# Order of VectorE's work at the end of a step: the first output rows' sum and statistics, and the last attention rows' normalisation

## The edit

`norm2(f, 0)`, the sum and the statistics of the first output rows, is put ahead of `normalise1(b, 3)`; before it stood between `normalise1(b, 3)` and `low_x1(b, 3)`. No instruction is added or taken away.

```diff
                     low(f, 1, 4 + c)
                     if att:
                         norm1(b, c)
+                norm2(f, 0)
                 if att:
                     normalise1(b, C - 1)
-                norm2(f, 0)
-                if att:
                     low_x1(b, C - 1)
                 for c in range(1, C):
                     norm2(f, c)
```

## The computation

```python
q, k, v = proj(Wq), proj(Wk), proj(Wv)          # 16 heads of 16
qf, kf = softplus(q) + 1e-6, softplus(k) + 1e-6
kv += outer(kt, vt); z += kt                    # running over the rows
out = (qt @ kv) / (qt . z + 1e-6)
x = layernorm(x + out @ Wo.T)
h = concat([x, -x])
h = relu(s0 * (h @ sign(k0))) * 2               # 1024 features
h = relu(s1 * (h @ sign(k1))) * 2               # 1024 features
x = layernorm(x + s2 * (h @ sign(k2)))          # 256 features
```

## Where the time went without the edit

| | before |
|---|---|
| time, median of 3 | 1117.96 us |
| time of the profiled execution | 1117.43 us |
| its span in the trace | 1115.6 us |
| PE (TensorE matmul) busy | 1096.8 us, 98% |
| DVE (VectorE) busy | 766.7 us, 69% |
| ACT (ScalarE) busy | 457.1 us, 41% |
| POOL (GpSimd) busy | 206.4 us, 18% |

### Its profile

How to read it: one execution, slowest core, us unless ns; L and a number is a source line. 1 busy time by engine, 2 the same in 40 slices (tenths; PEclk the granted TensorE clock), 3 DMA queues, 4 the chain that set the end, 5 groups by cost and what they waited for, 6 DMA issues and landing times.

```text
span 1115.6 us, 21526 instructions
## 1 busy us (share of the span) xinstructions
PE 1096.8 (98%) x7885; PEld 651.8 (58%) x7885; DVE 766.7 (69%) x1374; ACT 457.1 (41%) x808; POOL 206.4 (18%) x461
## 2 busy tenths in 40 slices
PE   8899999999999999999999999999999999999998
PEld 4456556565565656656565565655656556565654
DVE  6767678576776767767666775767857677676752
ACT  6751805417153261623617145180541715326131
POOL 2511202122030210302113021120212203021011
PEclk9999999999999999999999999999999999999999
DMA  5111202011020210201112021120201102020010
GB/s 173 34 34 34 57 14 56 19 47 43 14 56 19 56 33 24 65 5 52 33 28 62 5 53 32 33 56 14 56 19 46 43 14 56 19 56 14 9 29 19
DMA packets 86302, 42.74 MB, mean 38 GB/s; under 512 B 62864, under 2 KB 82192, under 8 KB 86288
## 3 DMA queue, kind: packets, MB, share of 16 engines
q1 hardware_dynamic: 86288, 42.56, 14.3%
HBM read 19.86 MB, written 8.39 MB: 25 GB/s over the span
## 4 chain that ended last, share of the span: by engine, by line
issue 67%; PE 16%; POOL 10%; DVE 5%; ACT 1%; POOLq 1%; DVEq 0%; ACTq 0%
PE ffn_ps L495 5%; PE att_ps L342 4%; POOL zc L1098 3%; POOL rs L1112 3%; PE ffn_ps L479 2%; PE s_ps L351 2%; POOL z_low L1103 2%; POOL rs L1109 1%; DVE zc L876 1%; DVE kf L870 1%; DVE qf L870 1%; DVE y L947 1%; POOL s_sb L1144 0%; PE att_ps L514 0%; PE ffn_ps L509 0%
## 5 line engine op out<-in xcount | busy, mean ns | idle before, releaser
L479 PE MATMUL ffn_ps<-h,w 128*128 128x512 f16 x2048 | 472.5, 379 | 0.0
L479 PEld LDWEIGHTS ffn_ps<-h,w 128*128 128x128 f16 x2048 | 193.1, 98 | 235.2 <-issue 22.0
L938 DVE SCALAR_TENSOR_TENSOR h<-ffn_ps,h 128x512 f16<-128x512 f32 x192 | 128.3, 682 | 138.0 <-ACT h L722 135.1
L722 ACT ACTIVATE h<-ffn_ps 128x512 f16<-128x512 f32 x192 | 109.8, 589 | 235.7 <-PE ffn_ps L479 235.1
L883 DVE TENSOR_TENSOR s_sb<-s_ps,causal 128x1024 f32<-128x1024 f32 x120 | 143.8, 1219 | 26.2 <-PE s_ps L388 26.2
L704 ACT ACTIVATE x1p<-x 128x256 f16<-128x256 f32 x64 | 26.6, 416 | 312.8 <-DVE x L923 312.8
L1109 POOL TENSOR_TENSOR rs<-mv,consts 128x1 f32<-128x1 f32 x64 | 12.5, 196 | 637.8 <-DVE mv L909 637.8
L495 PE MATMUL ffn_ps<-w,h 128*128 128x256 f16 x1024 | 117.1, 273 | 3.4 <-DVE y L947 3.4
L890 DVE RECIPROCAL den<-den 128x256 f32<-128x256 f32 x64 | 111.7, 1745 | 7.2 <-ACT den L694 7.2
L495 PEld LDWEIGHTS ffn_ps<-w,h 128*128 128x128 f16 x1024 | 98.9, 98 | 21.0 <-DVE y L947 7.6
L896 DVE TENSOR_TENSOR attn<-att_ps,den 128x256 f32<-128x256 f32 x64 | 27.2, 425 | 78.0 <-PE att_ps L441 77.9
(11 more groups left out here) (87 smaller groups left out, 1298.1 us busy)
## 6 DMA issues: line engine op xcount, KB each, us to landing
xt_sb<-x_t_dram SPq DMA_DIRECT2D x32, 256.0 KB, 2.7
x_sb<-x_dram SPq DMA_DIRECT2D x64, 128.0 KB, 2.0
out_dram<-y SPq DMA_DIRECT2D x64, 128.0 KB, 1.7
h<-k_dram SPq DMA_DIRECT2D x1, 1024.0 KB, 8.7
x1t<-x1p SPq DMA_TRANSPOSE x64, 2.6
h<-k_dram SPq DMA_DIRECT2D x1, 512.0 KB, 4.6
kt_half<-k_half SPq DMA_TRANSPOSE x30, 2.8
wk<-wk_t_dram SPq DMA_DIRECT2D x2, 128.0 KB, 2.2
```

The source lines that it names most:

```text
L479: mm = pe.matmul(ps[:], w1[:, d, m * P:(m + 1) * P], h1[:, h, d, :], start=(d == 0 and h == 0), stop=(d == FT - 1 and h == 1))
L722: act.activation(to[:, 0, m, :], of, ACT.Relu).then_inc(high_ready.sem, 1)
L938: dve.scalar_tensor_tensor(out=to[:, 1, m, :], in0=of, scalar=0.0, in1=to[:, 0, m, :], op0=ALU.max, op1=ALU.subtract).then_inc(low_ready.s ...
```

## Forecast, written ahead of the run

TensorE, busy for 98% of the span, was taken to bound the kernel. Removing its wait for the first output sum, 15 x 0.37 = 5.6 us with nothing added, gave 1112.4 us, between 1110.8 and 1115.4 us.

## Measured

The kernel needs nearly the same time, 0.48% less.

| | before | after |
|---|---|---|
| time, median | 1118.01 us (6 runs, 1117.43 to 1118.19) | 1112.30 us (6 runs, 1111.56 to 1114.65) |
| time of the profiled execution | 1117.43 us | 1114.65 us |
| its span | 1115.6 us | 1112.8 us |
| VectorE busy | 766.7 us | 768.1 us |

The ratio of the times is 0.9952, with a 95% interval of 0.9939 to 0.9965: 5.7 us less, about half a per cent. No engine has less work; the change took waiting away.

The account below looks back on a forecast made before the run.

Parts of the forecast that it names:

- The main cause: In each of 15 loop steps, TensorE's third output chunk waits for VectorE's first output sum; the wait should vanish.
- The size of the gain: Third output chunk starts 3.89 us after the first where 3.52 are needed: 0.37 us a step, 5.6 us in all.
- When the sum could start: VectorE's first output sum can start about 2.01 us after the first output matmul, just when VectorE goes idle.
- What was given back: On VectorE, normalisation some 0.3 us late; second output sum slightly earlier, about 0.25 us to spare before the fourth chunk.
- The transposed attention rows: Rows TensorE needs come hardly later; TensorE had waited 0.2 us for them in the whole run.
- The strongest way to the other side: Second sum held behind ScalarE wait, fourth chunk stalls over 0.37 us; 0.1 us more a step gives 1119.5 us; slower: 0.03.

Follow-up runs that it names:

- the sum alone ahead: Against the kernel before, only the first output rows' sum goes ahead of the last attention rows' normalisation, its statistics staying behind: 1112.53 us, ratio 0.9948.

## Looking back

### Why the prediction was right

**The main cause.** Before, TensorE, busy for 98% of the span, stopped at this place once in each of the 15 loop steps. Its third output chunk needs the PSUM bank that VectorE's first output sum frees, and this sum stood in VectorE's queue behind the normalisation of the attention rows, which waits for GpSimd's inverse deviation. VectorE did nothing for 0.93 us while the sum could have run. With the sum moved ahead of that wait, TensorE's four chunks run through without a gap, and the kernel takes 1112.30 us instead of 1118.01. That it is the bank, and not VectorE's order in itself, is shown by the kernel with the old order and two more banks, so that the third and fourth chunks wait for no bank: 1112.78 us, where the kernel before, run beside it, took 1118.54. That it is the wait for GpSimd is shown by making that wait 0.52 us longer, with one more power on GpSimd in each step: in the old order the kernel takes 1126.27 us, in the new one 1113.35.

**The size of the gain.** The prediction took 0.37 us a step and 5.6 us in all, from the distance of two chunks with the stop (3.89 us) and without it (3.52 us). Measured were 5.7 us between the medians and 5.8 us between the first and last output matmul of the traces, 0.39 us a step. The term was a little too small, because the 3.52 us came from the kernel's last step, where the weight loads have a short wait of their own:

```profile
1104.66 5.35 PEld L495 LDWEIGHTS ffn_ps<-w,h 128*128 128x128 f16 x50 [0.17 <-DVE h L938]
```

In the loop 64 matmuls without a stop take 7.15 us instead of the last step's 7.21, and two chunks are 3.49 us apart. The wait of the weight loads, 7.6 us in the page, was not the price: part of it hides behind matmuls still running. The distances between the starts of the matmuls gave the right size; the idle time of the loads would have given almost 2 us too much.

The Trainium skill, on its page "TensorE: Matmul & The Clock Gate", section "Back-to-back issue gap", gives N / 2.4 + 2.5 ns at the full clock as the isolated gap of a matmul of N columns, and says that streams of weight loads and matmuls depart from it; for 256 columns the formula gives 109 ns, an estimate by that page. Here a stream with one weight load for each matmul keeps the formula's distance: the 64 matmuls in 7.15 us, with the last lasting 0.27 us, are 109 ns apart.

**When the sum could start.** The forecast was 2.01 us after the first output matmul, just when VectorE goes idle. It was 1.99 us (517.44 less 515.45), directly behind the statistics of the attention rows.

**What was given back.** The forecast put the normalisation 0.3 us later and the second sum earlier than before. Counted from the first output matmul of the step, the normalisation came at 3.13 us instead of 2.95, 0.18 us later, so this term was a little too large: sum and statistics took 1.14 us (517.44 to 518.58), where 1.2 was estimated. The second sum came at 4.41 us instead of 4.80, where 4.51 was forecast, and ended at 4.89 us. The forecast's 0.25 us to spare were counted up to the fourth chunk's matmuls, which start at 5.24 us (48 x 0.1092). But its first weight load starts earlier, at 5.13 us in the trace, and needs the bank as well; with GpSimd made slower it began 0.05 us after the sum had ended (518.82 to 518.87). So about 0.2 us were to spare (5.13 less 4.89 less 0.05). Had the sum ended as late as forecast, at 5.01 us, less than 0.1 us would have been left. The margin is real and small: when GpSimd was made 0.52 us slower, it was used up and the loads waited 0.18 us a step.

**The transposed attention rows.** They were held to come hardly later. They came earlier: counted from the first output matmul, VectorE starts on their low half at 4.06 us after the change (519.51 less 515.45) and at 4.49 us before (519.13 less 514.64):

```profile
519.13 0.39 DVE L929 SCALAR_TENSOR_TENSOR x1p<-x,x1p 128x256 f16<-128x256 f32 x1
```

The new wait of 0.48 us for ScalarE is shorter than the sum and the statistics that had stood there. TensorE's wait of 0.2 us for the rows is not in the trace after, but that is no effect of the change: it stood at 49.91 us, in the opening, long before the first output matmul at 105.6 us, and with the sum alone ahead it was there again.

**The strongest way to the other side**, a fourth chunk stalled behind the second sum by more than the gain, did not come about, because of that margin. Even with the margin used up by one more power on GpSimd in each step, 4.7 of the 5.8 us remained.

### What to carry to other kernels

In the queue of an engine, an instruction that frees a buffer for the bottleneck should not stand behind a wait that has nothing to do with it. To find such a place, take the bottleneck's longest wait for another engine, look at what stood ahead of the releasing instruction in that engine's queue, and see whether the engine was idle there; then price it by the distance between the starts of the bottleneck's instructions, with and without the stop, times the number of steps. Check the next release as well, since the work put behind may now be late for it: here 0.2 us were left.

### What was not expected of the hardware

The profiled execution after took 1114.65 us, the longest of its six. Three windows of its opening: the window and its length, the busy us of PE, PEld, DVE, ACT and POOL, the granted clock, the DMA share, GB/s:

```profile
43.00:44.00 1.00, 0.81 (x4) 0.68 (x4) 0.44 (x2) 0.53 (x2) 0.00 (x0) 1.00 0.00 0
44.00:45.00 1.00, 0.48 (x3) 0.12 (x1) 0.56 (x2) 1.00 (x1) 0.00 (x0) 0.54 0.00 0
45.00:50.00 5.00, 5.00 (x6) 2.07 (x7) 2.45 (x7) 2.91 (x11) 0.83 (x2) 0.50 0.36 79
```

At 45 to 50 us TensorE was granted half of its clock, 1.2 GHz instead of 2.4, although it was busy throughout; before the clock fell, it had worked with gaps (8.29 of the 10 us from 30 to 40 us). The kernel before worked with such gaps too (7.96 of the same 10 us) and kept its full clock. The same eight matmuls of the first loop step in the timelines before and after:

```profile
44.34 3.70 PE L342 MATMUL att_ps<-xt_sb,wk 128*128 128x512 f32 x8 [0.52 <-DVE x L916]
```

```profile
44.89 6.68 PE L342 MATMUL att_ps<-xt_sb,wk 128*128 128x512 f32 x8 [0.52 <-DVE x L916]
```

This cost 2.98 us in that execution, and it hides part of the gain in the spans (1115.6 to 1112.8). It does not belong to the change. The opening's program is the same. Two of the six executions after the change have a mean granted clock of 1.000, and they took 1111.56 and 1111.80 us; of the seven executions of the kernel before that ran beside the experiments, five have a mean of 0.997. The trace of the old order with a slower GpSimd shows such a dip, shorter and somewhat earlier, where TensorE often waits for other engines, and its first output matmul starts only 0.8 us later than in the kernel before (106.4 against 105.6 us). Its window, with the same columns:

```profile
35.00:40.00 5.00, 5.00 (x36) 3.12 (x36) 3.19 (x10) 2.75 (x5) 2.78 (x3) 0.66 0.02 5
```

Five of the six traces have one in the opening, that of the kernel before has none. The Trainium skill, on its page "TensorE: Matmul & The Clock Gate", section "What's actually happening", says that the clock is halved by a gate that follows how busy TensorE has been; the two levels in the rows, 1.00 and 0.50, agree. Why the clock fell in some executions of the same opening and not in all was not settled.
